# Criss-cross attention over eight images: moving a block's scale and split, spreading steps differently, deeper buffers in the last image

### Which function is being tuned?

```python
q = jnp.einsum('nchw,oc->nohw', x, wq) + bq[None, :, None, None]
k = jnp.einsum('nchw,oc->nohw', x, wk) + bk[None, :, None, None]
v = jnp.einsum('nchw,oc->nohw', x, wv) + bv[None, :, None, None]
e_row = jnp.einsum('ncyx,ncyi->niyx', q, k)
e_col = jnp.einsum('ncyx,ncix->niyx', q, k)
e_col = jnp.where(diag, NEG, e_col)                       # diag: i == y
attn = jax.nn.softmax(jnp.concatenate([e_row, e_col], axis=1), axis=1)
a_row, a_col = attn[:, :w], attn[:, w:]
out = jnp.einsum('niyx,ncyi->ncyx', a_row, v) + jnp.einsum('niyx,ncix->ncyx', a_col, v)
return gamma * out + x
```

### Which lines change?

The block scale and the split of the next image's first block move: its amax, powers and scale now lie among the column energies, `split_hi` too, and `split_lo` between the maxima and the factors of the statistics; before, they lay among the column and row weights. The unscaling values `u_row`, `u_col` and `g_row` are worked out ahead of the column energies. `quarters` puts no step in the last quarter of the block that ends a group's rows, nor in the first half of the block that begins the next group's columns. In the last image the values have 16 slots (in the place of `qk_all`) and the residuals 8 (in the place of `x_ring`), the first of them loaded once the column energies are done.

```diff
 ROW_SLOTS = 4
+VT = 16
+RT = 8
...
     cuts = [(q * n + 3) // 4 for q in range(5)]
-    if not steps[0][2]:
-        cuts = [0, 0, n // 4, 5 * n // 8, n] if steps[0][3] == 0 else [0, n // 4, n // 2, 3 * n // 4, n]
+    if steps[0][2] and steps[-1][3] == NB - 1:
+        cuts = [0, n // 3, 2 * n // 3, n, n]
+    elif not steps[0][2]:
+        cuts = [0, 0, 0, n // 2, n] if steps[0][3] == 0 else [0, n // 4, n // 2, 3 * n // 4, n]
...
+        QK_ALL, X_RING = nc.lookup_mloc(qk_all).addr, nc.lookup_mloc(x_ring).addr
+        v_last = [nc.alloc_sbuf_tensor_at(f"v_last{i}", [S, L, 2, P], F16, offset=QK_ALL + i * L * 2 * P * 2)
+                  for i in range(VT)]
+        res_last = [nc.alloc_sbuf_tensor_at(f"res_last{i}", [P, BL], F32, offset=X_RING + i * BL * 4)
+                    for i in range(RT)]
...
         s_vin = [sem(f"v_loaded{i}") for i in range(VR)]
+        s_vlast = [sem(f"last_v_loaded{i}") for i in range(VT)]
+        s_reslast = [sem(f"last_residual_loaded{i}") for i in range(RT)]
...
+            def load_v_last(t):
+                g, row, j = t // STEPS, t % STEPS >= NB, t % NB
+                if t >= VT:
+                    sp.wait_ge(s_bmm, (N - 1) * PER_IMAGE + t + (SEED - VT + 1))
+                lines = (v_rows if row else v_cols)[N - 1, g, :, j * L:(j + 1) * L, :]
+                sp.dma_start(v_last[t % VT][:, :, :, :].rearrange("p l h c -> p l (h c)"), lines)\
+                    .then_inc(s_vlast[t % VT], 16)
+            def load_res_last(n):
+                if n >= RT:
+                    sp.wait_ge(s_out, (N - 1) * (CH * NB) + (SEED + n - RT + 1))
+                sp.dma_start(res_last[n % RT][:, :], x_chunk[N - 1, n // NB, n % NB]).then_inc(s_reslast[n % RT], 16)
+            def step_last(t):
+                g, row, j = t // STEPS, t % STEPS >= NB, t % NB
+                if t + VT < PER_IMAGE:
+                    load_v_last(t + VT)
+                if row:
+                    for i in ([j - 2] if 2 <= j else []) + ([j - 1, j] if j == NB - 1 else []):
+                        store_out(N - 1, g, i)
+                        if g * NB + i + RT < CH * NB:
+                            load_res_last(g * NB + i + RT)
...
-            def weights(k):
+            def weights(k, more):
...
                 alone(sp)
-                for j in range(VR):
-                    load_v(k, 0, False, j)
+                if more:
+                    for j in range(VR):
+                        load_v(k, 0, False, j)
+                else:
+                    for t in range(VT):
+                        load_v_last(t)
+                    for n in range(RT):
+                        load_res_last(n)
...
             with sp.Fori(1, N) as m:
-                weights(m - 1)
+                weights(m - 1, True)
...
                     project(m, b, quarters([(m - 1, g, row, j) for j in js]))
-            weights(N - 1)
-            for b, g, row, js in slots():
-                for j in js:
-                    step(N - 1, g, row, j)
+            weights(N - 1, False)
+            for t in range(PER_IMAGE):
+                step_last(t)
...
+            def step_last(n):
+                at = slice(n % NB * BL, (n % NB + 1) * BL)
+                pool.wait_ge(s_reslast[n % RT], 16 * (n // RT + 1))
+                alone(pool)
+                pool.wait_ge(s_rsum, (N - 1) * (CH * NB) + (SEED + n + 1))
+                pool.tensor_tensor(kept[:, at], res_last[n % RT][:, :], kept[:, at], ALU.add).then_inc(s_out, 1)
...
             weights(N - 1)
-            for b, g, row, js in slots():
-                for j in js:
-                    step(N - 1, g, row, j)
+            for n in range(CH * NB):
+                step_last(n)
...
                         act.activation(part, part, ACT.Exp).then_inc(s_cexp, 1)
+                    if more and i == 19:
+                        split_hi(k + 1, 0)
...
                                    ACT.Copy, scale=g_col[:, 0:1]).then_inc(s_cwhi, 1)
-                if more:
-                    split_hi(k + 1, 0)
...
+                dve.wait_ge(s_out, k * (CH * NB) + SEED)
+                alone(dve)
+                dve.wait_ge(s_cevA, k * (CH * NB // 2) + SEED)
+                dve.wait_ge(s_rsum, k * (CH * NB) + SEED)
+                dve.tensor_copy(u_row[:, :], sc_tab[:, :, 1]).then_inc(s_u, 1)
+                dve.tensor_reduce(u_col[:, 0:1], sc_tab[:, :, 1], AX.X, ALU.max).then_inc(s_u, 1)
+                dve.tensor_reduce(pmax1, pow_row, AX.X, ALU.max).then_inc(s_grow, 1)
+                dve.wait_ge(s_grow, 3 * k + 1)
+                dve.tensor_scalar(pinv1.bitcast(U32), pmax1.bitcast(U32), EXPONENT, EXPONENT,
+                                  ALU.bitwise_xor, ALU.bitwise_and).then_inc(s_grow, 1)
+                dve.wait_ge(s_grow, 3 * k + 2)
+                dve.tensor_scalar(g_row, pow_row.unsqueeze(2).to_broadcast([1, NB, L]), pinv1, 0.5,
+                                  ALU.mult, ALU.mult).then_inc(s_grow, 1)
+                dve.wait_ge(s_u, 2 * k + 2)
+                dve.wait_ge(s_grow, 3 * k + 3)
...
                         column_k(i + 1)
+                    if more and i == 10:
+                        block_amax(k + 1, 0)
+                    if more and i == 14:
+                        block_powers(k + 1, 0)
+                    if more and i == 17:
+                        block_scale(k + 1, 0)
...
-                for i in (2, 3):
-                    dve.wait_ge(s_ost[i], k * (16 * CH * NB // RR) + 16 * SEED)
-                    alone(dve)
...
-                dve.wait_ge(s_cevA, k * (CH * NB // 2) + SEED)
-                dve.wait_ge(s_rsum, k * (CH * NB) + SEED)
-                dve.tensor_copy(u_row[:, :], sc_tab[:, :, 1]).then_inc(s_u, 1)
-                dve.tensor_reduce(u_col[:, 0:1], sc_tab[:, :, 1], AX.X, ALU.max).then_inc(s_u, 1)
-                dve.tensor_reduce(pmax1, pow_row, AX.X, ALU.max).then_inc(s_grow, 1)
-                dve.wait_ge(s_grow, 3 * k + 1)
-                dve.tensor_scalar(pinv1.bitcast(U32), pmax1.bitcast(U32), EXPONENT, EXPONENT,
-                                  ALU.bitwise_xor, ALU.bitwise_and).then_inc(s_grow, 1)
-                dve.wait_ge(s_grow, 3 * k + 2)
-                dve.tensor_scalar(g_row, pow_row.unsqueeze(2).to_broadcast([1, NB, L]), pinv1, 0.5,
-                                  ALU.mult, ALU.mult).then_inc(s_grow, 1)
+                if more:
+                    split_lo(k + 1, 0)
...
                 dve.tensor_copy(g_col[:, :], g_ps).then_inc(s_g, 1)
-                if more:
-                    block_amax(k + 1, 0)
...
                                              op0=ALU.mult, op1=ALU.subtract).then_inc(s_cwlo, 1)
-                    if more:
-                        if i == 4:
-                            block_powers(k + 1, 0)
-                        if i == 8:
-                            block_scale(k + 1, 0)
-                            block_amax(k + 1, 1)
+                    if more and i == 8:
+                        block_amax(k + 1, 1)
...
                                       ALU.subtract).then_inc(s_rwlo, 1)
-                    if more and i == 4:
-                        split_lo(k + 1, 0)
-                dve.wait_ge(s_u, 2 * k + 2)
...
-            def step(k, g, row, j):
+            def step(k, g, row, j, last=False):
...
                     pe.wait_ge(s_rsum, k * (CH * NB) + (SEED + (g - 1) * NB + j + NB - 2))
-                used = (g * STEPS + (NB if row else 0) + j) // VR
-                pe.wait_ge(s_vin[j % VR], k * (16 * PER_IMAGE // VR) + 16 * (used + 1))
+                t = g * STEPS + (NB if row else 0) + j
+                if last:
+                    pe.wait_ge(s_vlast[t % VT], 16 * (t // VT + 1))
+                    v = v_last[t % VT]
+                else:
+                    pe.wait_ge(s_vin[j % VR], k * (16 * PER_IMAGE // VR) + 16 * (t // VR + 1))
+                    v = v_slot[j % VR]
                 hi, lo = (roww_hi, roww_lo) if row else (colw_hi, colw_lo)
-                v = v_slot[j % VR]
...
                     for i, (half, a) in enumerate(((0, hi), (0, lo), (1, hi))):
-                        last = pe.matmul(b_ps[j % 3][:, r * S:(r + 1) * S], v[:, r, half, :], a[:, j * L + r, :],
-                                         start=i == 0, stop=i == 2)
-                last.then_inc(s_bmm, 1)
+                        mm = pe.matmul(b_ps[j % 3][:, r * S:(r + 1) * S], v[:, r, half, :], a[:, j * L + r, :],
+                                       start=i == 0, stop=i == 2)
+                mm.then_inc(s_bmm, 1)
...
                     last.then_inc(s_ec, 1)
+                    if more and i == 13:
+                        turn_amax(k + 1, 0)
+                    if more and i == 15:
+                        spread_scale(k + 1, 0)
...
                     last.then_inc(s_cwT, 1)
-                    if more:
-                        if i == 4:
-                            turn_amax(k + 1, 0)
```

(4 more changed lines are left out.)

### What did one profiled run look like?

How to read it: one execution, slowest core, us unless ns; L and a number is a source line. 1 busy time by engine, 2 the same in 40 slices (tenths; PEclk the granted TensorE clock), 3 DMA queues, 4 the chain that set the end, 5 groups by cost and what they waited for, 6 DMA issues and landing times.

```text
span 4341.7 us, 101505 instructions
## 1 busy us (share of the span) xinstructions
PE 3802.8 (88%) x33072; PEld 2484.5 (57%) x33072; DVE 2672.4 (62%) x4191; ACT 1875.2 (43%) x4339; POOL 1321.1 (30%) x1359
## 2 busy tenths in 40 slices
PE   7997999979998899988899798997999979999776
PEld 3455555655555555555555555555555655556665
DVE  4557566676666766666555765667656676566533
ACT  3544444354443544444444444444444444444321
POOL 0004222332224322252222522234222432224524
PEclk9996999879996899959999599986999869997555
DMA  4442899649994589937889288882889638895689
GB/s 127 149 133 74 278 282 281 203 124 283 285 288 154 178 278 294 281 110 218 275 277 284 64 274 278 276 250 80 281 275 278 205 108 275 270 286 170 189 250 286
DMA packets 1064982, 971.29 MB, mean 224 GB/s; under 512 B 68048, under 2 KB 990160, under 8 KB 1064400
## 3 DMA queue, kind: packets, MB, share of 16 engines
q1 hardware_dynamic: 963024, 813.17, 60.9%
q10 hardware_dynamic: 101376, 151.01, 11.0%
HBM read 633.61 MB, written 330.30 MB: 222 GB/s over the span
## 4 chain that ended last, share of the span: by engine, by line
PE 34%; DMA 23%; DVE 15%; issue 10%; SPq 8%; ACT 7%; POOL 3%; POOLq 0%; ACTq 0%; DVEq 0%
DMA res<-in_x 12%; PE bank L830 10%; PE bank L867 8%; DMA v_slot<-v_dram 8%; PE bank L897 7%; DVE xl L624 6%; POOL kept L422 3%; DVE v_st L631 3%; DMA out<-kept 3%; DVE x_amax L606 3%; PE bank L915 2%; PE bank L931 2%; ACT row_st L474 2%; SPq L301 2%; PE bank L893 2%
## 5 line engine op out<-in xcount | busy, mean ns | idle before, releaser
L422 POOL TENSOR_TENSOR kept<-res,kept 128x384 f32<-128x384 f32 x768 | 859.3, 1123 | 2389.3 <-DMA res<-in_x 1363.2
L830 PE MATMUL bank<-wv_hi,xh 128*128 128x512 f16 x2304 | 891.4, 387 | 0.0
L830 PE MATMUL bank<-wv_lo,xh 128*128 128x512 f16 x2304 | 887.0, 385 | 0.0
L830 PE MATMUL bank<-wv_hi,xl 128*128 128x512 f16 x2304 | 885.8, 384 | 0.0
L631 DVE SCALAR_TENSOR_TENSOR v_st<-bank,v_st 128x512 f16<-128x512 f32 x576 | 395.2, 686 | 764.3 <-ACT v_st L481 763.2
L867 PE MATMUL bank<-colw_hi,v_slot 96*128 96x96 f16 x6144 | 549.9, 217 | 156.0 <-ACT kept L490 100.3
L867 PE MATMUL bank<-roww_hi,v_slot 96*128 96x96 f16 x6144 | 538.1, 215 | 140.8 <-DMA v_slot<-v_dram 116.2
L654 DVE TENSOR_SCALAR kept<-bank,u_col,gbv 128x384 f32<-128x384 f32 x384 | 348.6, 929 | 472.5 <-PE bank L867 337.5
L867 PEld LDWEIGHTS bank<-colw_hi,v_slot 96*128 96x128 f16 x6144 | 469.3, 104 | 279.8 <-ACT kept L490 140.0
L481 ACT ACTIVATE v_st<-bank 128x512 f16<-128x512 f32 x576 | 347.4, 603 | 642.8 <-PE bank L830 641.2
L490 ACT ACTIVATE kept<-bank,gbv,u_col 128x384 f32<-128x384 f32 x384 | 372.9, 999 | 505.1 <-PE bank L867 279.6
(11 more groups left out here) (115 smaller groups left out, 5401.9 us busy)
## 6 DMA issues: line engine op xcount, KB each, us to landing
v_slot<-v_dram SPq DMA_DIRECT2D x1536, 192.0 KB, 4.1
x_ring<-in_x ACTq DMA_DIRECT2D x192, 768.0 KB, 7.1
v_dram<-v_st SPq DMA_DIRECT2D x576, 256.0 KB, 4.6
res<-in_x SPq DMA_DIRECT2D x768, 192.0 KB, 5.0
out<-kept SPq DMA_DIRECT2D x768, 192.0 KB, 5.0
row_exp_dram<-row_st SPq DMA_DIRECT2D x192, 144.0 KB, 4.6
kept<-row_exp_dram SPq DMA_DIRECT2D x192, 144.0 KB, 2.3
x_ring<-in_wvT SPq DMA_DIRECT2D x1, 1024.0 KB, 5.5
```

What stands on the lines that cost most here:

```text
L422: pool.tensor_tensor(kept[:, j * BL:(j + 1) * BL], res[:, j % RR, :], kept[:, j * BL:(j + 1) * BL], ALU.add).then_inc(s_out, 1)
L830: last = pe.matmul(v_ps[(b * GR + j) % 2], v[:, b % 2, c, j * P:(j + 1) * P], w[:, c, :], start=c == 0 and i == 0, stop=c == CH - 1 and i ...
```

### How long did it take before?

| what | value |
|---|---|
| time, median of three runs (lowest to highest) | 4349.34 us (4335.78 to 4356.73) |
| the profiled execution, time / span | 4343.5 us / 4341.7 us |
| busy, TensorE / VectorE / ScalarE / GpSimd | 88% / 62% / 43% / 30% |
| mean rate of the DMA | 224 GB/s |
| chain that ended last, by kind | PE 34%, DMA 23%, DVE 15%, issue 10%, SPq 8%, ACT 7%, POOL 3% |
| `xl` split (VectorE, line 624) | 192 times, mean 2495 ns |
| `x_amax` (VectorE, line 606) | 192 times, mean 1735 ns |
| statistics between the energies and the first column weight of one image | 3486.03 to 3491.90 us |

### What did the forecast say?

Three places had different limits: GpSimd delaying VectorE's split, store waits at borders, DMA in the tail's row steps. Savings of 57, 42 and 27 us sum to 126 from 4349, or 4223; it took 4228 us, between 4180 and 4285.

### What happened to the run time?

Change in run time: -2.5%.

The changed kernel takes 4234.86 us (median; 4232.11 to 4236.16), against 4351.78 us for the kernel before, timed beside it: a ratio of 0.975, 95% interval 0.9728 to 0.9773. It is 2.5% faster. The span of the profiled execution went from 4341.7 to 4230.2 us, 111.5 us less.

A forecast was written before the change was run, and what follows sets the result against it.

The forecast's parts named there:

- The size of that saving: Row weights of seven images: without the next image's split, 28.4 us falls to 18.84, 9.6 us saved each.
- What the new place costs: Column energies and statistics: the moved split takes 2.5 us, about 1 us under ScalarE's exponentials, costing 1.5 us an image.
- the scale and maxima fit in VectorE's gaps: Column energies: the next block's scale and maxima were to fit in VectorE's gaps; only the split's 1.5 us was charged.
- The borders: Where channel groups end: no steps during store waits (VectorE 5.8 us, ScalarE 3.8), 2 us at 21 borders, 42 us.
- the give-back: At the borders: part of the saved waiting comes back, as the next quarters hold six steps each; 2 us counted.
- The tail: Last image: sixteen slots let row values load under the DMA-unbound column steps, saving 27 us.
- 15 us for transfers taken out of the last group: Tail's last group: 16 loads, 3.1 MB, and 8 residuals leave a full stretch, about 15 us.
- 3 us a group for fewer waits: Tail: fewer waits for values add 3 us in each group, within the 27 us.
- The feared other side: Split still 14.4 us in its new place, 4 us more an image; borders and tail give nothing: 4376 us; slower 0.02.

### Why was the prediction right in its total, and which terms were off?

I predicted 4228 us, and 4235 us was measured: 117 us saved, where the sum was 126 less a margin of 5. The total is closer than the terms, and that is in part luck: one was too large by 14 us, one too large by 15, and one too small by 14, so that the errors partly cancelled.

**The main cause is the split of the next image's first block, which GpSimd held up.** In the kernel before, VectorE's split of that block (the tile `xl`, the low half of `x`) lay among the row weights and took 14.4 us instead of 1.8, seven times. Timelines of VectorE and of GpSimd, at the first and the sixth image:

```profile
390.64 14.45 DVE L624 SCALAR_TENSOR_TENSOR xl<-x_ring,sc_tab,xh 128x1536 f16<-128x1536 f32 x1
...
2994.62 14.44 DVE L624 SCALAR_TENSOR_TENSOR xl<-x_ring,sc_tab,xh 128x1536 f16<-128x1536 f32 x1
```

```profile
384.61 18.86 POOL L412 TENSOR_TENSOR kept<-kept,res 96x384 f32<-96x384 f32 x24
...
2988.58 18.86 POOL L412 TENSOR_TENSOR kept<-kept,res 96x384 f32<-96x384 f32 x24
```

GpSimd's run of 24 multiplies ends at 384.61 + 18.86 = 403.47 and at 3007.44 us. The split begins 6.0 us into the run and ends at 405.09 and at 3009.06, both times 1.6 us after it, and so in all seven images. These seven are alike, so they can't tell waiting from being slowed; the other 185 splits of the same kernel can. 112 of them took 1.81 us. The other 73 took 1.88 to 2.64 us: each met one of GpSimd's adds of the residual at its start, and each ended 1.61 to 1.62 us after that add, however much of the add was left. One of them, with GpSimd's next add:

```profile
1547.28 1.00 POOL L422 TENSOR_TENSOR kept<-res,kept 128x384 f32<-128x384 f32 x1 [1.60 <-DMA res<-in_x]
1547.49 2.41 DVE L624 SCALAR_TENSOR_TENSOR xl<-x_ring,sc_tab,xh 128x1536 f16<-128x1536 f32 x1
1549.02 1.74 POOL L422 TENSOR_TENSOR kept<-res,kept 128x384 f32<-128x384 f32 x1 [0.74 <-DMA res<-in_x]
```

So the split was not slowed in proportion; it waited for GpSimd and then took its usual time. With GpSimd's row multiplies left out of the old kernel, the unmoved split took 1.80 us (one run, which also took GpSimd's own pace out of the stage and saved 84 us). Loads that land beside the split aren't the reason: in the old kernel the last of them ended 5.5 to 5.7 us after its start, in every image. With the scale and the splits put back in the changed kernel, it took 14.45 us again and the whole lost 46 us (0.9857 of the old time, against 0.975). The Trainium skill, page "SBUF — State Buffer", section "SBUF: two separate sides", states that VectorE and GpSimd share one pair of SBUF ports as "an **exclusive lock**, not a bandwidth split", which a VectorE instruction with two inputs in SBUF needs. By that rule, the traces agree: `xl` reads `x_ring` and `xh`, both in SBUF, and stood still, while the low halves of the row weights, with one input in PSUM, took 0.54 to 0.55 us each, amid the same run and after it. The measured wait was longer than the one instruction for which the page has the lock held: it lasted to the end of GpSimd's unbroken run, 16 multiplies more.

**The size of that saving: right. What the new place costs: too small.** The forecast took the row weights with the split, 28.4 us, less those of the last image without it, 18.84 us, or 9.6 us an image, and the stages give 8.5 in the row and 1.1 in the column weights. But it charged the energies and statistics 1.5 us, and they rose by 2.6 to 3.9 us in the seven images, 24.5 us in all eight. From the second to the seventh image, with the scale and the splits put back, the stage took about 61.4 us, against 64.0 to 64.8 as changed and 60.9 before. So about 0.5 us is the unscaling values worked out ahead, and about 3 us is the scale and the splits. The step that failed is "the scale and maxima fit in VectorE's gaps". VectorE in the changed kernel:

```profile
3406.65 1.75 DVE L654 TENSOR_REDUCE x_amax<-x_ring 128x1 f32<-128x1536 f32 x1
3408.32 0.54 DVE L768 TENSOR_REDUCE stats<-bank 96x4 f32<-96x384 f32 x1
3408.78 0.54 DVE L737 TENSOR_REDUCE stats<-kept 96x4 f32<-96x384 f32 x1
3409.35 0.92 DVE L733 COPY k_col<-qk_col 64x384 f32<-64x384 f32 x1
...
3439.25 1.82 DVE L672 SCALAR_TENSOR_TENSOR xl<-x_ring,sc_tab,xh 128x1536 f16<-128x1536 f32 x1
3440.99 0.25 DVE L799 TENSOR_TENSOR stats<-stats 96x96 f32<-96x96 f32 x1
```

The stage's pace is one energy step of 2.0 us on TensorE, and VectorE was idle for only about 0.5 us of each. The maxima, 1.75 us, pushed back the next `k_col` and TensorE waited for it: its step began at 3410.33, where steps of 2.0 us from 3403.05 would have begun at 3409.1, 1.3 us late. TensorE's own small matmul for the scale (0.51 us) then stood on the chain too. In the statistics the split took 1.8 us in the place of about 1.0 us that VectorE had spent on the unscaling values before, 0.8 us more. So this part of the change saved 43 us in its own stages and not 57. How much of that the blocks behind give back is open: with the scale and splits put back they took 18 us less in the one trace, which is within the spread of single executions (28 us).

**The borders: right in sign, 1.3 us each in the place of 2.** The forecast took the waits for stores (5.8 and 3.8 us a border) and guessed that a good part comes back. In the stages the blocks took 27.5 us less over 21 borders, and with the old placing put back alone the kernel took 33 us more. The waits for stores fell from 117.0 us on VectorE and 81.2 on ScalarE to 11.8 and nothing. Where the rest went is seen in TensorE's waits, in the changed kernel and then in the old one, 420 to 3960 us:

```profile
PE bank L919 <- DMA v_slot<-v_dram: 144.6, 165, 3.1
PE bank L919 <- ACT kept L538: 49.7, 54, 1.6
```

```profile
PE bank L867 <- DMA v_slot<-v_dram: 107.9, 117, 2.3
PE bank L867 <- ACT kept L490: 91.3, 49, 4.5
```

The profile books such waits on weight loads too (80.8 us in the place of 130.2 for ScalarE's eviction, 73.2 in the place of 53.1 for values), mostly at the same moments. Counted once where they overlap, TensorE waits 49 us less for these evictions (81.1 in the place of 130.5) and 44 us more for values (170.6 in the place of 126.3). That fits the give-back the forecast had named and sized too low: the steps stand closer together, and four slots feed them late. More slots for the values in the blocks were not tried, so this part is read from the waits and not shown.

**The tail: right in its mechanism, 41 us in the place of 27.** The forecast had 15 us for transfers taken out of the last group and 3 us a group for fewer waits. The last group gained 19.4 us, about the 18 forecast for it. The step that failed is the 3 us in the first three, which gained 6.7, 9.2 and 6.2 us. In each of these three about 19 MB are moved in both kernels (96 transfers of 192 KB are 18.9 MB), so the question was only how full the DMA stays between the row steps. In the last group 14.0 MB are left to move in the place of 18.0; at the 302 GB/s of the row steps before, the 4 MB are worth an estimated 13 us, so the forecast's 15 us was about right. With 16 slots the values of the row steps are fetched ahead under the column steps, and those of the next column steps before the stores have landed, and the share over a whole group rises from about 0.9 to 1.0. With four slots of values and the eight of residuals kept, nearly all of it was gone: 69.7, 70.6 and 71.2 us for those groups, the tail 280.5 us. The two rings need each other at the end: eight residual slots were worth at most 2.4 us with four slots of values and about 10 us with sixteen, 8.5 of them in the last group, where only residuals and stores are left to load the DMA. These are single traces, and three traces of one and the same tail spread over 3.5 us.

The feared other side, in which the split stretches in its new place too, did not come: it lies where GpSimd has nothing to do, and took 1.82 us.

### What carries over to other kernels?

When a VectorE instruction with two operands in SBUF takes many times its usual length, look at where GpSimd's run of instructions ends: if it ends one instruction's length earlier, put the VectorE instruction where GpSimd is idle, even onto the critical path. Before work is moved into "idle" time, compare its length with one gap and not with the sum of the gaps; 0.5 us in each step of 2 us does not hide 1.75 us when the next step needs that engine. In a stage bound by transfers, size the rings so that they still load while the compute stalls on a store, and deepen all the rings that share the queue: here the residuals' ring alone gave almost nothing (2.4 us), and beside the deeper values' ring about 10.

### What was not expected of the hardware?

- The split did not get in between two instructions of an unbroken GpSimd run. That run was 24 multiplies in 18.86 us, 0.79 us each, and the split, which began 6.0 us into it, waited through all that were left, the one under way and 16 more. Where GpSimd paused between its instructions, as in the three lines above with 0.74 us between two adds, the split waited only for the add under way, and the next add then ended 0.86 us after the split. The wait is as long as the rest of the unbroken run, not as one instruction.
- TensorE's clock followed the rings. In the tail of the kernel before, the mean granted clock over a group was 0.52 to 0.57 (0.50 is the 1.2 GHz level), with short rises in the column steps; with 16 slots the column steps ran without gaps and the clock rose to 2.4 GHz for them:

```profile
4188.00:4198.00 10.00, 9.97 (x208) 9.07 (x206) 8.30 (x10) 7.20 (x8) 0.35 (x1) 1.00 1.09 254
4218.00:4228.00 10.00, 0.00 (x0) 0.00 (x0) 0.00 (x0) 0.00 (x0) 8.49 (x9) 0.50 1.04 388
```

  TensorE was busy for 9.97 of 10 us in the first stretch and idle in the second, and the DMA's share was above 1 in both. In the first three groups TensorE then waited up to 24 us for stores, so most of what the 2.4 GHz level gave was slack; that is read from the waits, and a slower clock with the same rings was not tried.
- The DMA moved 388 GB/s when it had only residuals and stores, at a share of 1.04, and about 250 GB/s at 1.09 to 1.19 while it fetched values under the column steps of the changed tail. By their layout the values of a row step go in pieces of 512 bytes, the residuals and stores in pieces of 1,536; that this is the reason was not tried.
